# Two weight loads issued from ScalarE's queue, one identity loaded later, and scale tables computed earlier, in an eight-core four-block transformer kernel

## The chip, the cores and the metric

The kernel runs on 8 cores of one Trainium2 chip. Each core works alone on one of eight batch items; no core talks to another. The metric is the device time in microseconds of the slowest of the eight cores.

## The reference, cut to what matters

The reference pushes an activation `x` of shape (8, 112, 256) through four transformer blocks, with a second input `ctx_1024` of shape (8, 375, 256) as the context of the cross attentions. All arithmetic is float32, 16 heads.

- Block L0: causal self attention, residual and layer norm; cross attention over the context, residual and layer norm; a mixture of 8 experts with top-2 routing, residual and layer norm.
- Block L1: self attention and cross attention whose queries, keys, values and probabilities are quantised to 8-bit levels with learned scales `d_q1` to `d_w2`, then a gated feed-forward layer.
- Block L2: causal attention with 64-wide heads, queries from `x`, keys and values from the first 112 context rows.
- Block L3: causal self attention, cross attention, feed-forward layer.

The change touches the very beginning: the self attention of L0,

```python
Q = (q_in @ wq + bq).reshape(Bq, Sq, H, HD)
Kp = (k_in @ wk + bk).reshape(Bq, Sk, H, HD)
scores = jnp.einsum('bqhd,bkhd->bhqk', Q, Kp) / jnp.sqrt(jnp.float32(HD))
```

and a set of small tables that are made from the learned scales and used only from L1 on.

## The kernel before, in words

One core holds its 112 tokens on 112 partitions. There is one program for all eight cores. A list of steps, written out by hand as words (`k0 q0 k1 s0 mx0 ...` for a self attention), is walked by every engine in the same order; each engine issues only its own part of a step and waits on semaphores for the parts of the others. So the position of a step in the list is its position in each engine's queue. TensorE (PE) does projections (`k`, `q`, `v`), scores (`s`), transposes of probabilities (`tp`) and the products with the values (`av`); VectorE (DVE) does the maxima (`mx`), the key masks and the low halves of split numbers; ScalarE (ACT) does exponentials (`ex`) and copies out of PSUM (`kce`, `te`); GpSimd (POOL) does row-wise additions; SyncE (SP) issues every transfer.

**The first steps** (line numbers of the profile): `trx` turns `x` into `hT` with two PE transposes that need `x` and the float32 identity `ident` (L592) and two DVE copies (L1073). `k0` multiplies `hT` with the first half of the key matrix `wk` (L605), and DVE adds the bias and spreads the result into eight masked copies, `keys_self` (L1137), which reads `cols`, an array with all column biases, masks and scales. `q0` multiplies with the query matrix `wq` (L605 again), and ACT adds the bias (L839). `k1` follows on PE, then `s0`: a matmul that puts the causal mask into PSUM (L659, needs the 16-bit `ident16` and `causal16`) and the scores (L672). DVE's maximum is L1174.

**The transfers.** SP issues them one after the other in the order of its list: `x`, `ident`, `wk` (`load(sp, L0_ATTN[1])`), `cols`, `wq` (`load(sp, L0_ATTN[0])`), `ident16`, `causal16`, `identh` (these three on one semaphore, `half_in`, which `s0` awaits at 48), `wv`, the transposed context, the cross attention's key and value matrices, `rows` (15 row vectors broadcast to all 112 partitions, 1680 KB), the output matrix `sa_wo`, and so on; then five small arrays of the router on the semaphore `route_in`, and ten transfers of 1 MB with the experts' weights. `identh`, a float16 identity, has a single reader: DVE's `tile_rows` in step `bt` (L1276) just ahead of the experts.

**The tables.** Step `tables` is seven small DVE instructions (L1024 to L1034) that read only `cols`. ACT and POOL have a wait for it at the same place of the list. It stands among the steps that are filled into L0's self attention, ahead of the first key projection of the context (`kc`, L619, read out by ACT in L847 and by DVE in L1157).

**What follows** near the change: `te` copies turned probabilities (ACT L901, DVE L1201), `wh` and `wo` multiply by `sa_wo` (L743), DVE adds the residual `xb`, which POOL makes from `x` and `rows` (L957, L976), into `x` (L1252), and the layer norm begins (L1043).

Of the kernel before, what the change touches and what calls it, by code (L numbers as in the profile page):

```python
# [209 lines left out]
def network_steps():  # L210
    k0, v0 = context(L0CA)
# [3 lines left out]
    v2 = [[("v2", L2AT, h), ("v2e", L2AT, h)] for h in range(4)]  # L215
    out = attention_steps(L0SA, after=[("cols", None)], fill=[[("tables", None)] + k0[0], k0[1], v0[0]])
    out += attention_steps(L0CA, gap=[v0[1][0], v0[2][0]], after=[v0[1][1], v0[2][1]])
# [72 lines left out]
def network(nc, t, out):  # L290
    plan = Plan()
    steps, key_of = plan.steps, plan.key
    with ExitStack() as ctx:
# [10 lines left out]
        ident, ident16, identh = sb("ident", [128, 128]), sb("ident16", [128, 128], BF16), sb("identh", [128, 128], F16)  # L304
# [31 lines left out]
        weight = {"L0_xattn_router_w": router_w[:]}  # L336
# [176 lines left out]

        def load(sp, name):
            sp.dma_start(weight[name], t[name].rearrange("(k p) n -> p k n", p=128)).then_inc(w_in[name], 16)

# [4 lines left out]
        with nc.Block() as block:  # L521
            @block.sync
            def _(sp):

                sp.dma_start(x[:], t["x"]).then_inc(s["x_in"], 16)
                sp.dma_start(ident[:], t["ident"]).then_inc(s["ident_in"], 16)
                load(sp, L0_ATTN[1])
                sp.dma_start(cols[:], t["cols"]).then_inc(s["cols_in"], 16)
                load(sp, L0_ATTN[0])
                sp.dma_start(ident16[:], t["ident16"]).then_inc(s["half_in"], 16)  # L530
                sp.dma_start(causal16[:], t["causal16"]).then_inc(s["half_in"], 16)
                sp.dma_start(identh[:], t["identh"]).then_inc(s["half_in"], 16)
                load(sp, L0_ATTN[2])
# [12 lines left out]
                             ).then_inc(s["route_in"], 16)  # L546
                sp.dma_start(eb2[:], t["L0_xattn_e_b2"]).then_inc(s["route_in"], 16)
                for i in range(2):
                    sp.dma_start(b1[:, i], t["e_b1T"].rearrange("p e m -> p (e m)")).then_inc(s["route_in"], 16)
# [21 lines left out]
            def _(pe):  # L571
                pe.wait_ge(s["ident_in"], 16)
                for st in steps:
# [55 lines left out]
                    elif kind == "s":  # L629
# [25 lines left out]
                        if L is L0SA and n == 0:  # L655
                            pe.wait_ge(s["half_in"], 16 * 3)
                            pe.wait_ge(s["pad_done"], 1)
# [121 lines left out]
                    elif kind == "bt":  # L779

                        pe.wait_ge(s["route_in"], 80)
                        pe.transpose(to[:, 0:128], b1[:].rearrange("p a j -> p (a j)"), ident[:]).then_inc(s["ring_full"], 1)
# [6 lines left out]
                    elif kind == "rt2":  # L789
                        pe.wait_ge(s["comb_done"], 1)  # L790
                        pe.transpose(to[0:E, 0:T], comb[:], ident[0:T, 0:T]).then_inc(s["ring_full"], 1)
                    elif kind == "rt3":
                        wait_emptied(pe, ("rt2", L.name))
                        pe.wait_ge(s["route_in"], 80)
                        pe.matmul(to[0:T, 0:D], cbT, eb2[:], start=True, stop=True).then_inc(s["ring_full"], 1)

            @block.scalar
            def _(act):

                act.wait_ge(s["pad_done"], 1)  # L800
                act.activation(touched[:], neghalf[:], ACT.Exp)
# [202 lines left out]
            def _(dve):  # L1004
# [10 lines left out]
                for st in steps:  # L1015
# [254 lines left out]
                    elif kind == "bt":  # L1270

                        dve.wait_ge(s["b1_high"], 1)
                        dve.wait_ge(s["half_in"], 16 * 3)
                        dve.tensor_tensor(b1_parts[64:128, :], frm[64:128, 0:128], b1_parts[64:128, :], ALU.subtract
# [26 lines left out]
                    elif kind == "rt1":  # L1301

                        r = rt
                        wait_full(dve, key)
                        dve.wait_ge(s["route_in"], 80)
                        dve.tensor_tensor(lg[:], frm[0:T, 0:E], rb_row[:], ALU.add).then_inc(ring_mark(key), 1)
# [71 lines left out]
```

## Time and profile before

| what | value |
| --- | --- |
| median of 3 runs | 293.72 us (293.35 to 296.14) |
| the profiled execution's own time | 293.8 us |
| span of its slowest core (core 3), first to last instruction | 292.0 us |
| spans of the eight cores | 286.3 to 292.0 us |
| PE busy | 240.4 us, 82% of the span |
| DVE busy | 180.4 us, 62% |
| ACT busy | 139.2 us, 48% |
| POOL busy | 27.1 us, 9% |
| bytes moved | 35.67 MB, mean 122 GB/s |
| chain that ended last | PE 51%, DVE 16%, ACT 15%, issue 12%, DMA 2% |

Busy shares are means over the whole span; the stage that the change touches is the first 30 us. There one reads the chain of waits, the timeline of each engine, the landing times of the transfers, and what the transfer engines moved per microsecond. A line of the timeline gives start and length in us, engine, line, operation, the tiles (result <- operands), the shapes, and in brackets how long the engine had been idle and what released it. "SPq" is SP's queue: its lines are the issue of a transfer, not the transfer.

### The profile page before, as it was taken

What the parts mean: (1) busy time and instruction counts of PE and PEld (TensorE: products, weight loads), DVE (VectorE), ACT (ScalarE), POOL (GpSimd) and SP (SyncE); (2) the same over time, 40 slices, a digit from 0 to 9 for tenths busy, and PEclk for the clock granted to TensorE, in tenths of its full rate; (3) what the DMA queues carried; (4) which work ended last, traced back from release to release, by engine and by line L of the source; (5) the groups of instructions that cost most, each with busy time, mean ns of one, the idle gap of its engine ahead of it and who ended that gap; (6) DMA issues with size and microseconds to landing.
All of it is one profiled execution on the core that took longest, in us unless ns stands there. A gap on an engine that the chain in (4) does not pass through costs nothing.

```text
span 292.0 us, 5239 instructions; the slowest of 8 cores (286.3 to 292.0 us)
## 1 busy us (share of the span) xinstructions
PE 240.4 (82%) x1794; PEld 198.8 (68%) x1794; DVE 180.4 (62%) x469; ACT 139.2 (48%) x405; POOL 27.1 (9%) x68
## 2 busy tenths in 40 slices
PE   0997699849999999974594997998978868799796
PEld 0765478639999999752462786887856545579575
DVE  2456579767678767677658984434563663689510
ACT  2174178525444445367613994426360370378411
POOL 0001200020000000012112440100000001000010
PEclk9999989957999999997568555799999995799759
DMA  6999999995189999996000000000000000000000
GB/s 130 229 211 284 292 295 295 283 272 177 54 268 307 291 309 316 303 320 212 0 2 1 1 3 0 1 2 0 0 2 0 2 1 0 2 1 2 0 2 16
DMA packets 23033, 35.67 MB, mean 122 GB/s; under 512 B 1960, under 2 KB 19568, under 8 KB 22384
## 3 DMA queue, kind: packets, MB, share of 16 engines
q1 hardware_dynamic: 23008, 35.35, 41.9%
q8 instruction: 15, 0.25, 0.3%
q14 instruction: 10, 0.08, 0.1%
HBM read 35.23 MB, written 0.11 MB: 121 GB/s over the span
## 4 chain that ended last, share of the span: by engine, by line
PE 51%; DVE 16%; ACT 15%; issue 12%; POOL 2%; DMA 2%; SPq 1%; DVEq 0%; ACTq 0%; POOLq 0%
PE ring L605 9%; PE ring L764 8%; ACT P L880 8%; PE attn_out L775 7%; PE ring L743 4%; PE turned L687 4%; PE ring L664 4%; ACT P L890 3%; PE attn_out L750 3%; DMA attn_w<-in_L_xattn_sa_wq_dram 2%; ACT P_turned L901 2%; PE attn_out L723 2%; DVE P_turned L1201 2%; PE ring L672 2%; DVE negm L1174 2%
## 5 line engine op out<-in xcount | busy, mean ns | idle before, releaser
L687 PE MATMUL turned<-ident,P 112*125 112x112 f32 (+1 forms) x208 | 41.8, 323 | 5.7 <-ACT P L890 2.8
L687 PEld LDWEIGHTS turned<-ident,P 112*125 112x125 f32 (+1 forms) x208 | 33.1, 207 | 15.6 <-DVE P_turned L1201 5.6
L880 ACT ACTIVATE P<-ring,negm 112x112 f32<-112x112 f32 (+1 forms) x80 | 34.8, 449 | 17.4 <-DVE negm L1174 16.7
L1174 DVE TENSOR_REDUCE negm<-ring 112x1 f32<-112x375 f32 (+1 forms) x44 | 24.5, 561 | 10.8 <-PE ring L672 5.9
L1201 DVE TENSOR_TENSOR P_turned<-turned,P_turned 125x336 f16<-125x336 f32 (+1 forms) x44 | 23.4, 533 | 7.3 <-ACT P_turned L901 7.3
L664 PE MATMUL ring<-keys_context_plain,keys_self 128*112 128x375 f16 x96 | 23.3, 361 | 3.6 <-DVE keys_self L1120 3.5
L764 PEld LDWEIGHTS ring<-hT,late_w 128*128 128x128 f32 x192 | 25.4, 206 | 0.2
L764 PE MATMUL ring<-hT,late_w 128*128 128x112 f32 x192 | 25.1, 288 | 0.0
L981 POOL TENSOR_TENSOR nrm<-nrm,neghalf 112x1 f32<-112x1 f32 x11 | 6.2, 568 | 196.3 <-DVE nrm L1046 196.3
L901 ACT ACTIVATE P_turned<-turned 125x336 f16<-125x336 f32 (+1 forms) x44 | 21.1, 479 | 2.3 <-PE turned L687 2.1
L880 ACT ACTIVATE P<-ring,negm,dmul 112x112 f32<-112x112 f32 (+1 forms) x32 | 17.6, 562 | 6.8 <-POOL negm L989 6.8
L723 PEld LDWEIGHTS attn_out<-values_context,P_turned 125*128 125x128 f16 (+1 forms) x336 | 17.1, 103 | 2.4 <-DVE P_turned L1201 1.2
L723 PE MATMUL attn_out<-values_context,P_turned 125*128 125x16 f16 (+1 forms) x336 | 16.1, 172 | 1.5 <-DVE P_turned L1201 1.0
L880 ACT ACTIVATION_READ_ACCUMULATOR P<-ring,negm 112x1 f32 x80 | 16.9, 211 | 0.0
L605 PEld LDWEIGHTS ring<-hT,late_w 128*128 128x128 f32 x80 | 13.1, 226 | 4.5 <-issue 3.7
L664 PEld LDWEIGHTS ring<-keys_context_plain,keys_self 128*112 128x112 f16 x96 | 11.5, 142 | 6.7 <-issue 3.8
L605 PE MATMUL ring<-hT,late_w 128*128 128x112 f32 x80 | 13.8, 317 | 2.3 <-DVE hT L1071 2.3
L605 PEld LDWEIGHTS ring<-hT,attn_w 128*128 128x128 f32 x56 | 9.4, 241 | 5.4 <-DMA attn_w<-in_L_xattn_sa_wk_dram 1.8
L1206 DVE TENSOR_SCALAR P_turned<-turned 125x336 bf16<-125x336 f32 (+1 forms) x20 | 10.5, 527 | 4.1 <-PE turned L687 3.7
L605 PE MATMUL ring<-hT,attn_w 128*128 128x112 f32 x56 | 10.1, 333 | 3.5 <-DMA attn_w<-in_L_xattn_sa_wk_dram 1.4
L890 ACT ACTIVATE P<-P,rq 112x375 f32<-112x375 f32 (+1 forms) x24 | 12.5, 546 | 0.1
L1172 DVE TENSOR_REDUCE negmax<-ring 112x1 f32<-112x375 f32 (+1 forms) x20 | 11.0, 558 | 2.0 <-PE ring L672 1.5
(184 smaller groups left out, 483.6 us busy)
## 6 DMA issues: line engine op xcount, KB each, us to landing
late_w<-in_L_xattn_e_w_dram SPq DMA_DIRECT2D x12, 1024.0 KB, 14.5
ff_w<-in_L_xattn_e_w_dram SPq DMA_DIRECT2D x2, 1024.0 KB, 15.4
attn_w<-in_L_xattn_e_w_dram SPq DMA_DIRECT2D x2, 1024.0 KB, 11.4
late_w<-in_L_xattn_wkv_dram SPq DMA_DIRECT2D x1, 2048.0 KB, 12.9
ff_w<-in_L_xattn_ff_w_dram SPq DMA_DIRECT2D x1, 2048.0 KB, 12.2
rows<-in_rows_dram SPq DMA_DIRECT2D x1, 1680.0 KB, 17.2
ff_w<-in_L_xattn_ff_w_dram SPq DMA_DIRECT2D x1, 1024.0 KB, 16.2
attn_w<-in_L_xattn_wq_dram SPq DMA_DIRECT2D x1, 1024.0 KB, 12.6
```

The costliest lines, as they stand in the source:

```text
L605: last = pe.matmul(to[:, i * T:(i + 1) * T], wtile(w, kt, c, 128), src[:, kt, :], start=kt == 0, stop=kt == KT - 1)
L664: last = pe.matmul(Sx, qH[:, n, lq, :], kT[:, lk, mt, :], start=i == 0, stop=i == 2)
L687: last = pe.transpose(TP[j % 2][0:w, i * T:(i + 1) * T], P[0:T, j % NP, i * w:(i + 1) * w], ident[0:T, 0:T])
L723: last = pe.matmul(O[half][:, ho * L.hd:(ho + 1) * L.hd], p, v, start=c == 0 and ti == 0, stop=c == L.chunks - 1 and ti == len(terms) - 1)
L743: last = pe.matmul(to[0:T, 0:D], OT[:, kt, :], wtile(L.w["o"], kt, 0, D), start=kt == 0, stop=kt == nk - 1)
L764: last = pe.matmul(to[:, i * T:(i + 1) * T], expert[e][0][:, kt, m * 128:(m + 1) * 128], hT[:, kt, :], start=False, stop=i == GM - 1 and k ...
L775: last = pe.matmul(Y[e % 2][0:T, 0:D], hidS[:, e % 2, m, lh * T:(lh + 1) * T], w2_halves[e % 2][lw][:, m, :], start=m == 0 and i == 0, sto ...
L880: last = act.activation(P[0:T, j % NP, cs], frm[0:T, cs], ACT.Exp, bias=negm[:, j % 4, i:i + 1], scale=scale, accum_out=sums[:, parity(L), ...
L890: last = act.activation(P[0:T, j % NP, cs], P[0:T, j % NP, cs], ACT.Copy, bias=MAGIC, scale=rq[:, j % 4, i:i + 1])
L901: act.activation(PT[0:L.chunk, j % NT, 0:w], TP[j % 2][0:L.chunk, 0:w], ACT.Copy).then_inc(s["tp_hi"], 1)
L1174: dve.tensor_reduce(negm[:, j % 4, 0:L.per], src, AX.X, ALU.max, negate=True).then_inc(s["max_done"], 1)
L1201: ins = dve.tensor_tensor(PT[0:L.chunk, j % NT, w:2 * w], src, PT[0:L.chunk, j % NT, 0:w], ALU.subtract)
```

## The change

The query and key matrices of L0's self attention are issued by ACT at the head of its program instead of by SP, the key matrix first. The transfer of `identh` moves from the eighth place of SP's list to behind the router's three small arrays and counts on `route_in`, so `half_in` is awaited at 32 instead of 48 and `route_in` at 96 instead of 80. The step `tables` moves from the filling of L0's self attention to right behind `cols`, ahead of `k0`.

```diff
-    out = attention_steps(L0SA, after=[("cols", None)], fill=[[("tables", None)] + k0[0], k0[1], v0[0]])
+    out = attention_steps(L0SA, after=[("cols", None), ("tables", None)], fill=[k0[0], k0[1], v0[0]])
...
                 sp.dma_start(x[:], t["x"]).then_inc(s["x_in"], 16)
                 sp.dma_start(ident[:], t["ident"]).then_inc(s["ident_in"], 16)
-                load(sp, L0_ATTN[1])
                 sp.dma_start(cols[:], t["cols"]).then_inc(s["cols_in"], 16)
-                load(sp, L0_ATTN[0])
                 sp.dma_start(ident16[:], t["ident16"]).then_inc(s["half_in"], 16)
                 sp.dma_start(causal16[:], t["causal16"]).then_inc(s["half_in"], 16)
-                sp.dma_start(identh[:], t["identh"]).then_inc(s["half_in"], 16)
                 load(sp, L0_ATTN[2])
...
                 sp.dma_start(eb2[:], t["L0_xattn_e_b2"]).then_inc(s["route_in"], 16)
+                sp.dma_start(identh[:], t["identh"]).then_inc(s["route_in"], 16)
...
-                            pe.wait_ge(s["half_in"], 16 * 3)
+                            pe.wait_ge(s["half_in"], 16 * 2)
...
-                        pe.wait_ge(s["route_in"], 80)
+                        pe.wait_ge(s["route_in"], 96)
...
             def _(act):
 
+                for name in (L0_ATTN[1], L0_ATTN[0]):
+                    load(act, name)
                 act.wait_ge(s["pad_done"], 1)
                 act.activation(touched[:], neghalf[:], ACT.Exp)
...
                         dve.wait_ge(s["b1_high"], 1)
-                        dve.wait_ge(s["half_in"], 16 * 3)
+                        dve.wait_ge(s["route_in"], 96)
```

The other two waits on `route_in` (PE in `rt3`, DVE in `rt1`) go from 80 to 96 in the same way.

## Rows read from the trace of the kernel before

**Rows 1.** Spans and mean granted TensorE clock of three of the eight cores.
```profile
core 3: 292.0 us, clock 0.865
core 6: 286.3 us, clock 0.881
core 7: 291.7 us, clock 0.859
```
**Rows 2.** Chain that ended last, core 3, 0 to 30 us: start, length, what.
```profile
2.62 6.40 DMA attn_w<-in_L_xattn_sa_wq_dram
9.06 2.05 PE ring L605 x8
...
19.79 0.11 DVE dinv L1024
...
20.54 0.58 ACT keys_context_plain L847
```
**Rows 3.** Timeline, core 3, 0 to 12 us: start, length, engine, line.
```profile
0.72 1.28 ACT L801 ACT_TABLE_LOAD   x1 [0.72 <-PEq L1366]
...
1.64 0.42 SPq L515 DMA_DIRECT2D attn_w<-in_L_xattn_sa_wk_dram  x1
...
5.17 0.64 PE L592 MATMUL ring<-ident,x 112*128 112x112 f32 x2 [5.17 <-DMA ident<-in_ident_dram]
...
5.65 0.46 DVE L1073 COPY hT<-ring 128x112 f32<-128x112 f32 x2 [3.34 <-PE ring L592]
...
7.25 1.20 PE L605 MATMUL ring<-hT,attn_w 128*128 128x112 f32 x4 [1.44 <-DMA attn_w<-in_L_xattn_sa_wk_dram]
...
7.31 0.95 SPq L515 DMA_DIRECT2D attn_w<-in_L_xattn_sa_wo_dram  x1
...
8.55 1.15 DVE L1137 SCALAR_TENSOR_TENSOR keys_self<-ring,cols 128x896 f32<-128x896 f32 x1 [2.44 <-PE ring L605]
...
11.27 1.70 PE L672 MATMUL ring<-keys_self,qT 128*112 128x448 f32 x2
```
**Rows 4.** Transfers of core 3: KB each, us from issue to landing.
```profile
attn_w<-in_L_xattn_sa_wk_dram SPq DMA_DIRECT2D x1, 256.0 KB, 5.6
...
attn_w<-in_L_xattn_sa_wo_dram SPq DMA_DIRECT2D x1, 256.0 KB, 17.4
...
cols<-in_cols_dram SPq DMA_DIRECT2D x1, 67.0 KB, 5.3
```
**Rows 5.** Busy by stretch, core 3; the last three columns: PE clock, DMA share, GB/s.
```profile
2.00:3.00 1.00, 0.00 (x0) 0.00 (x0) 0.31 (x1) 0.21 (x2) 0.00 (x0) 1.00 0.55 142
3.00:4.00 1.00, 0.00 (x0) 0.00 (x0) 0.00 (x0) 0.00 (x0) 0.00 (x0) 1.00 1.19 93
...
7.00:8.00 1.00, 0.76 (x3) 0.76 (x4) 0.00 (x0) 0.00 (x0) 0.00 (x0) 1.00 1.03 256
```
**Rows 6.** Waits of ACT, core 3, 0 to 40 us: total, times, longest.
```profile
ACT keys_context_plain L847 <- DVE magic_masked L1034: 0.9, 1, 0.9
```
**Rows 7.** Timeline, core 3, 22 to 35 us.
```profile
24.87 0.72 POOL L976 TENSOR_TENSOR xb<-x,rows 112x256 f32<-112x256 f32 x1
...
26.84 1.34 PE L743 MATMUL ring<-attn_w,OT 128*112 128x256 f32 x4
```
**Rows 8.** Waits of PE for transfers, core 7, from 14 us on.
```profile
PE ring L743 <- DMA attn_w<-in_L_xattn_sa_wo_dram: 0.6, 1, 0.6
```
**Rows 9.** Timeline of DVE, core 3: first layer norm, tile_rows, the norm behind the experts.
```profile
28.68 0.43 DVE L1043 BATCH_NORM_STATS2 stats<-x 112x6 f32<-112x256 f32 x1
...
60.63 0.19 DVE L1276 TENSOR_TENSOR tile_rows<-identh 128x64 f16<-128x64 f16 x1
...
122.43 0.43 DVE L1043 BATCH_NORM_STATS2 stats<-x 112x6 f32<-112x256 f32 x1
```
**Rows 10.** Timeline of DVE, core 5: the same two layer norms.
```profile
26.85 0.43 DVE L1043 BATCH_NORM_STATS2 stats<-x 112x6 f32<-112x256 f32 x1
...
120.79 0.43 DVE L1043 BATCH_NORM_STATS2 stats<-x 112x6 f32<-112x256 f32 x1
```

More of the change, by code:

```diff
@@ L512, in scores_in, with load @@
             return L.per * L.keys
-        def load(sp, name):
-            sp.dma_start(weight[name], t[name].rearrange("(k p) n -> p k n", p=128)).then_inc(w_in[name], 16)
+        def load(eng, name):
+            eng.dma_start(weight[name], t[name].rearrange("(k p) n -> p k n", p=128)).then_inc(w_in[name], 16)
         def load_expert(sp, e):
@@ L793, in _ @@
                         wait_emptied(pe, ("rt2", L.name))
-                        pe.wait_ge(s["route_in"], 80)
+                        pe.wait_ge(s["route_in"], 96)
                         pe.matmul(to[0:T, 0:D], cbT, eb2[:], start=True, stop=True).then_inc(s["ring_full"], 1)
@@ L1304, in _ @@
                         wait_full(dve, key)
-                        dve.wait_ge(s["route_in"], 80)
+                        dve.wait_ge(s["route_in"], 96)
                         dve.tensor_tensor(lg[:], frm[0:T, 0:E], rb_row[:], ALU.add).then_inc(ring_mark(key), 1)
```

## The prediction, made before the changed kernel was run

> **What bounds the kernel now.** I first read the spans of the cores, because the time is that of the slowest: core 3 with 292.0 us, core 7 0.3 us behind it [rows 1]. The profiled execution took 293.8 us, 1.8 us more than its longest span; it lies 0.1 us above the median of 293.72, so I sum against it and carry the sum to the median.
>
> Then the chain of waits at the start. Until 9.06 us it is one transfer: the query matrix, issued at 2.62, takes 6.40 us, and PE starts `q0` and `k1`, 2.05 us together, when it has landed [rows 2]. The timeline shows the same for the key matrix: `hT` is finished at 5.65 + 0.46 = 6.11, and PE idles until 7.25, when `wk` lands [rows 3]. So on core 3 two transfers hold up PE. With `hT` at 6.11 and both matrices there, `k0`, `q0`, `k1` would run back to back, 1.20 + 2.05 = 3.25 us, and end at 9.36 instead of 11.11. That is the ceiling of this part: 1.75 us.
>
> Further down the chain stand the tables: they begin at 19.79, and ACT's first read of the context keys follows only at 20.54 [rows 2]. The waits say it from ACT's side: it idles 0.9 us for the last table, though it needs none for that read [rows 6].
>
> Does a microsecond at the start reach the end? Core 5 comes to the first layer norm 28.68 - 26.85 = 1.83 us ahead of core 3, and to the norm behind the experts still 122.43 - 120.79 = 1.64 us ahead [rows 9, 10]. So about nine tenths of an early gain survive the attention and the experts. Between them and the end the cores differ by more than that, and the granted clock goes with it: core 6 ends at 286.3 with a mean of 0.881, core 3 at 292.0 with 0.865 [rows 1].
>
> **The two matrices.** SP's issue of `wk` was third, at 1.64 [rows 3]. ACT's first instruction stands at 0.72 [rows 3], so I take `wk` to be issued at about 0.73 and `wq` one issue (0.42) and a gap later, at about 1.2: 0.9 and 1.4 us earlier. ACT's table load (1.28) moves behind the two issues, to about 1.6 to 2.9; ACT has nothing else until `q0` is done, so it costs nothing, and would cost at most its 0.9 us of delay if it had.
>
> What matters is the landing. Upper bound of the gain: the times from issue to landing stay as they are. Then `wk` lands at 0.73 + 5.6 = 6.3 [rows 4], `wq` at 1.2 + 6.4 = 7.6 [rows 2], PE runs from about 6.35 without a hole and ends `k1` at 9.6: 1.5 us earlier. Lower bound: the transfer engines are the limit, and two queues share them evenly. Then ident, of 176 KB with `x`, waits for as many bytes of weights, 176 KB at 93 GB/s [rows 5], 1.9 us; and `wq`, which had 112 + 64 + 256 + 67 + 256 = 755 KB up to its own end in one queue, completes when two equal shares of 512 KB have passed, 269 KB more at 256 GB/s [rows 5], 1.05 us later, which puts the end of `k1` 1.05 us later than now. I take a gain of 0.9 us, nearer the upper end: in the stretch from 2 to 3 us the engines are busy 0.55 of the time and move 142 GB/s, and from 3 to 4 us they are over-full with only 93 GB/s, against 256 later [rows 5]. That is a stretch in which packets are slow, not one in which bytes are many, and a second queue that starts a microsecond earlier lets the slow starts of several tensors overlap.
>
> A rule of the Trainium skill speaks against this value. In "DMA: Bandwidth & Descriptors", section "Issuing engines are not separate DMA queues", it says that transfers started by several engines run on the same 16 engines and interleave, and that this saves only the time of issuing. By that rule this part would be worth nothing, since 142 to 256 GB/s show engines at work; the sum would then be the tables' 0.75 us alone. The row at 2 to 3 us, with 45% of the engines' time unused, agrees with the rule only from 3 us on.
>
> **What SP loses.** `cols`, `ident16` and `causal16` are issued earlier, since one or two issues of about 0.47 us ahead of them are gone. `causal16` and `ident16` are awaited only by `s0`, which comes behind 2.05 us of `q0` and `k1`. `identh` is read at 60.63 [rows 9]; it is issued at about 19 us, behind arrays whose neighbours need up to 17.4 us to land [rows 4], so some 24 us are left. The waits at 96 instead of 80 add nothing for the same reason. If that cover were gone it would cost its landing on DVE ahead of the experts.
>
> **The tables at the start.** DVE now makes them behind `cols` and ahead of the key copies. `cols` was issued right behind `wk`, at 1.64 + 0.47 = 2.1 [rows 3], and landed at 2.1 + 5.3 = 7.4 [rows 4]; issued at 1.64 it lands at 6.9 at the same latency. The seven instructions took 0.75 us [rows 2] and so end at 7.7 (8.2 without the earlier issue). The key copies need `k0`, which ends at 7.6 in the upper case, take 1.15 [rows 3], and end at 8.9 to 9.3. The scores start behind `k1`, at 9.6 or later. So the tables cost nothing there: `q0` and `k1` hide them, with 0.3 us to spare in the tightest case; without that cover they would cost up to 0.75. ACT waits for the tables ahead of `q0`'s bias, due after 8.5: no cost. POOL sits in its wait for `rows` until 24 us anyway.
>
> **The tables' old place.** ACT's read can start when PE has finished the context keys' projection, right where the tables began, so up to 20.54 - 19.79 = 0.75 us of the chain goes [rows 2]. Next late is `te1`'s copy on ACT, which then waits for the same ACT instruction. I take 0.75.
>
> **What takes over.** On core 3 the sum is 0.9 + 0.75 = 1.65 us. But `sa_wo` lands at 7.31 + 17.4 = 24.7, and PE uses it at 26.84 [rows 3, 4, 7]: 2.1 us of slack, of which 1.65 go. On core 7, only 0.3 us shorter, the slack is already used up: PE waits 0.6 us for `sa_wo` [rows 8]. There the whole gain becomes wait, except for what `sa_wo` itself lands earlier. That transfer is issued behind thirteen others on the same engines; it moves by the time that the transfers as a whole start earlier, between 0 and the 0.9 us of `wk`'s issue: I take 0.5. POOL's `xb` ends at 25.6 [rows 7] and leaves some 2.6 us until the addition ahead of the norm at 28.68 [rows 9], more than the gain. So core 3 would end at 290.4 and core 7 at 291.2, and the slowest falls from 292.0 to 291.2 (0.8) when core 7 is as unlucky, to about 290.5 (1.5) when no core is. Middle: **1.1 us**, 292.6 against the median.
>
> **The rivals.**
> 1. *The landings don't move*: ACT's queue only shares the engines, or the table load of 1.28 us runs ahead of the two issues, so that `wk` goes out at 2.05 and `wq` at 2.5, about as now. What is left is the tables' 0.75 less what `sa_wo` takes: 0.6 us, 293.1. For it: DMA share of 1.19 and 1.03 [rows 5]. Against it: the issues are really at 0.73 if the program order holds.
> 2. *The start is slower*: even sharing, as in the lower bound. `wq` lands 1.05 us later and the tables give back 0.75 at best; on a core where `cols` lands late the key copies lose the rest of the tables' 0.75. Between +0.3 and +1.1: 294.0 to 294.8. It decides from the point where `wq` lands after 9.1 + 0.75 = 9.8 us. "DMA: Bandwidth & Descriptors", section "Queues, rings and completion order", gives this mechanism a name: each engine takes turns between queues, packet by packet. No row of one queue shows it.
> 3. *The clock is dealt anew*: every stretch at half clock shifts against the work, and the slow cores end like core 6, 286.3 + 1.8 = 288.1, or half way, 290.
> 4. *The clock is dealt worse*: a slow core gains another such stretch, as in the longest run of 296.14; with the change 297.
>
> **How the numbers follow.** Forecast 0.50 (291.9 to 293.3 by itself), rival 1 0.19, rival 2 0.15, rival 3 0.11, rival 4 0.05. Predicted is the likeliest, 292.6 us. The range from 290.8 to 294.5 takes in forecast, rivals 1 and 2, and leaves out 3 and 4, 0.16. Faster by over 1%, about what a measurement of this kernel can tell from no change (under 290.8), is rival 3, 0.11; slower by over 1% (over 296.7) is rival 4, 0.05; the rest, 0.84, lies within 1%.
>
> **What would show it.** Right: issues of `wk` and `wq` on ACT's queue near 0.7 and 1.2; PE's idle time ahead of `k0` and `q0` gone or moved to ident; `k1` ending near 10.2; no wait of L847 for a table; a wait of L743 for `sa_wo` on more cores than one. Wrong: ident landing after 6 us, `wq` after 9 us, or DVE's tables running into the scores' start.

## The result, and the profile after

The changed kernel takes 291.86 us in the median against 293.71 of before, measured beside it: a ratio of 0.9946, 95% interval 0.9923 to 0.997, or 0.9 to 2.3 us less. The same kernel once more, in another comparison, gave 292.47 us and 0.9978 (0.9956 to 1.0). The first lies just under the lower edge of the forecast's own 291.9 to 293.3, the second inside it; both lie inside the range of 290.8 to 294.5 and within 1% of no change.

The slowest of eight cores is a rough measure for so little, so a second number goes through this text: the mean of the eight spans, averaged over runs. Runs in the slower state, in which the cores of one die show a lower clock, are left out of it. It is 289.54 us for before (112 runs, standard error 0.05) and 287.84 for the changed kernel (27 runs, 0.11): **1.70 us less in the mean core**. The time itself, over the same runs, falls from 293.24 to 292.08, 1.16 us. The gap between the two is a point of its own below: part of the 1.70 is the clock's.

Spans and mean granted TensorE clock of three cores after (against [rows 1]; core 1 is the slowest now):

```profile
core 1: 289.4 us, clock 0.863
...
core 4: 285.5 us, clock 0.880
...
core 7: 289.2 us, clock 0.864
```

The timeline of core 3 after, 0 to 12 us, answers to [rows 3]. Lines of PE have numbers lower by two: L590 is the old L592, L603 the old L605, L741 the old L743.

```profile
0.73 0.47 ACTq L515 DMA_DIRECT2D attn_w<-in_L_xattn_sa_wk_dram  x1
...
1.23 0.48 ACTq L515 DMA_DIRECT2D attn_w<-in_L_xattn_sa_wq_dram  x1
...
1.74 1.28 ACT L801 ACT_TABLE_LOAD   x1 [1.74 <-issue]
...
5.24 0.63 PE L590 MATMUL ring<-ident,x 112*128 112x112 f32 x2 [5.24 <-DMA ident<-in_ident_dram]
...
5.72 0.46 DVE L1073 COPY hT<-ring 128x112 f32<-128x112 f32 x2 [3.41 <-PE ring L590]
...
6.14 2.88 PE L603 MATMUL ring<-hT,attn_w 128*128 128x112 f32 x12 [0.27 <-DVE hT L1073]
6.37 1.00 SPq L515 DMA_DIRECT2D attn_w<-in_L_xattn_sa_wo_dram  x1
6.84 0.20 DVE L1024 RECIPROCAL dinv<-cols 128x8 f32<-128x8 f32 x1 [0.65 <-DMA cols<-in_cols_dram]
...
7.48 0.17 DVE L1034 TENSOR_SCALAR magic_masked<-cols 128x8 f32<-128x8 f32 x1
7.56 1.14 DVE L1137 SCALAR_TENSOR_TENSOR keys_self<-ring,cols 128x896 f32<-128x896 f32 x1
...
11.03 0.62 DVE L1174 TENSOR_REDUCE negm<-ring 112x4 f32<-112x448 f32 x1 [0.82 <-PE ring L670]
```

The two weights go out at 0.73 and 1.23, the table load behind them. PE runs `k0`, `q0` and `k1` as one group of 12 matmuls with no hole, 6.14 to 9.02; before it waited 1.44 us ahead of `k0` and then for `wq`, and `k1` ended at 11.11. What PE waits for now is `ident`. The tables stand between `cols` and the key copies.

Busy by stretch of core 3 after, columns as in [rows 5]: from 3 to 4 us the one queue moved 93 GB/s, the two move 354.

```profile
2.00:3.00 1.00, 0.00 (x0) 0.00 (x0) 0.32 (x1) 1.00 (x1) 0.00 (x0) 1.00 0.45 125
3.00:4.00 1.00, 0.00 (x0) 0.00 (x0) 0.00 (x0) 0.23 (x2) 0.00 (x0) 1.00 1.23 354
```

Transfers of core 3 after (against [rows 4]; KB each, us from issue to landing):

```profile
attn_w<-in_L_xattn_sa_wk_dram ACTq DMA_DIRECT2D x1, 256.0 KB, 4.3
attn_w<-in_L_xattn_sa_wq_dram ACTq DMA_DIRECT2D x1, 256.0 KB, 5.4
attn_w<-in_L_xattn_sa_wo_dram SPq DMA_DIRECT2D x1, 256.0 KB, 16.1
...
cols<-in_cols_dram SPq DMA_DIRECT2D x1, 67.0 KB, 5.2
ident<-in_ident_dram SPq DMA_DIRECT2D x1, 64.0 KB, 4.0
```

Timeline of core 3 after, 15 to 21 us: the context keys' read (against the chain of [rows 2] and the wait of [rows 6]).

```profile
16.97 0.58 ACT L847 ACTIVATE keys_context_plain<-ring,cols 128x375 f16<-128x375 f32 x1 [0.32 <-PE ring L617]
```

ACT reads the context keys at 16.97 instead of 20.54, released by PE and no longer by a table. The wait that was feared shows on one core of eight, in the waits of core 1 (against [rows 8]):

```profile
PE ring L741 <- DMA attn_w<-in_L_xattn_sa_wo_dram: 0.8, 1, 0.8
```

### The profile page after: what moved, and what is told of

Its sections match the earlier page's. It is cut to its first block, busy times and chain, and to the rows that moved or that the text cites. A ratio compares the mean times of both kernels' runs of the same rounds, so it can differ in the third digit from the quotient of the medians.

```text
span 289.4 us, 5237 instructions; the slowest of 8 cores (285.5 to 289.4 us)
## 1 busy us (share of the span) xinstructions
PE 237.8 (82%) x1794; PEld 197.7 (68%) x1794; DVE 180.5 (62%) x469; ACT 139.1 (48%) x405; POOL 27.2 (9%) x68
## 4 chain that ended last, share of the span: by engine, by line
PE 50%; DVE 14%; ACT 13%; issue 12%; DMA 7%; POOL 2%; SPq 2%; ACTq 0%; DVEq 0%; POOLq 0%
PE ring L762 11%; ACT P L880 8%; PE ring L603 7%; PE attn_out L773 7%; DMA attn_w<-in_L_xattn_sa_wo_dram 7%; PE ring L741 5%; PE turned L685 4%; ACT P L890 3%; PE ring L662 3%; PE attn_out L748 3%; DVE keys_self L1120 2%; DVE negm L1174 2%; ACT P_turned L901 2%; PE attn_out L721 2%; PE ring L624 2%
## 5 line engine op out<-in xcount | busy, mean ns | idle before, releaser
L662 PE MATMUL ring<-keys_context_plain,keys_self 128*112 128x375 f16 x96 | 20.9, 330 | 4.7 <-DVE keys_self L1120 3.5
L603 PEld LDWEIGHTS ring<-hT,late_w 128*128 128x128 f32 x80 | 12.6, 219 | 5.0 <-issue 4.3
L603 PE MATMUL ring<-hT,late_w 128*128 128x112 f32 x80 | 13.4, 310 | 2.9 <-DVE hT L1071 2.9
L662 PEld LDWEIGHTS ring<-keys_context_plain,keys_self 128*112 128x112 f16 x96 | 10.4, 130 | 7.1 <-issue 3.8
L852 ACT ACTIVATE values_context<-ring 125x256 f16<-125x256 f32 x6 | 2.3, 386 | 20.8 <-PE ring L624 20.8
L773 PE MATMUL attn_out<-keys_self,hid 128*112 128x256 f16 x64 | 11.8, 273 | 0.4 <-DVE hid L1286 0.4
```

What stands on the lines that cost most here:

```text
L603: last = pe.matmul(to[:, i * T:(i + 1) * T], wtile(w, kt, c, 128), src[:, kt, :], start=kt == 0, stop=kt == KT - 1)
L662: last = pe.matmul(Sx, qH[:, n, lq, :], kT[:, lk, mt, :], start=i == 0, stop=i == 2)
L773: last = pe.matmul(Y[e % 2][0:T, 0:D], hidS[:, e % 2, m, lh * T:(lh + 1) * T], w2_halves[e % 2][lw][:, m, :], start=m == 0 and i == 0, sto ...
```

## The experiments

Each variant was profiled once on all eight cores and timed in several rounds beside the kernel before. The table has the start of six marks in us from the span's start, each the mean of eight cores of one profile; then the mean of the eight spans over all its runs, less that of before (289.54); the same at equal half-clock time, which is explained below the table; and the ratio of times. Two profiles of the same kernel differ by 0.3 to 0.7 us in a mark, so a smaller difference between two single profiles tells nothing by itself; where a wait is listed on every core, or an interval within one core repeats, less can be told.

| variant | `k0` | key copies | first max | context keys | first norm | norm behind experts | mean span | at equal half-clock time | ratio of times (95%) |
| --- | --- | --- | --- | --- | --- | --- | --- | --- | --- |
| before | 6.28 | 7.63 | 11.89 | 18.76 | 27.35 | 121.58 | 0 | 0 | 1 |
| before again (`r0_before`) | 5.75 | 7.07 | 11.40 | 18.27 | 26.91 | 120.97 | +0.2 | 0.0 | 1.0017 (0.9989 to 1.0046) |
| changed | 6.07 | 7.43 | 10.91 | 17.12 | 25.56 | 119.97 | -1.8 | -1.0 | 0.9946 (0.9923 to 0.997) |
| changed again (`r1_after`) | 5.74 | 7.06 | 10.40 | 16.44 | 24.97 | 119.45 | -1.5 | -1.1 | 0.9978 (0.9956 to 1.0) |
| weights alone (`e1_weights_only`) | 5.59 | 6.95 | 10.34 | 17.31 | 25.80 | 120.18 | -1.1 | -1.1 | 0.9974 (0.9948 to 0.9999) |
| tables alone (`e2_tables_only`) | 5.86 | 7.11 | 11.31 | 17.61 | 25.95 | 119.84 | -1.4 | -0.4 | 0.9983 (0.9949 to 1.0017) |
| one queue (`e3_one_queue`) | 5.92 | 8.34 | 11.77 | 18.22 | 26.60 | 120.48 | -1.0 | -0.1 | 1.0001 (0.9973 to 1.0029) |
| `ident` first on ACT (`e4_heads_first`) | 6.04 | 7.93 | 11.39 | 17.90 | 26.29 | 120.27 | -1.3 | -0.4 | 1.0001 (0.9963 to 1.0039) |
| `sa_wo` earlier (`e5_wo_first`) | 5.88 | 7.30 | 10.62 | 16.88 | 25.61 | 119.50 | -1.6 | -1.1 | 0.9982 (0.9951 to 1.0012) |
| tables behind `k1` (`e6_tables_behind_k1`) | 5.62 | 7.12 | 10.65 | 16.85 | 25.27 | 119.25 | -1.7 | -1.6 | 0.9957 (0.9927 to 0.9987) |
| halves (`e8_halves`) | 4.77 | 7.14 | 11.01 | 17.43 | 26.05 | 119.99 | -1.4 | -0.9 | 1.0004 (0.9972 to 1.0037) |
| `identh` in its old place (`e10_identh_stays`) | 5.91 | 7.36 | 10.77 | 17.01 | 25.51 | 119.52 | -1.8 | -1.1 | 0.9968 (0.9936 to 1.0001) |
| halves, `cols` early (`e11_halves_cols_early`) | 4.62 | 5.91 | 11.37 | 17.63 | 26.22 | 120.30 | -1.3 | -0.7 | 0.9985 (0.9956 to 1.0014) |
| the same, `sa_wo` earlier (`e12_halves_cols_wo`) | 4.62 | 5.91 | 11.45 | 17.79 | 26.55 | 120.25 | -0.9 | -0.7 | 0.9984 (0.9959 to 1.001) |

Standard errors of the mean spans lie between 0.14 and 0.29 us. They also carry the granted clock (in the runs with the tables alone its mean is 0.870, with the weights alone 0.864, before 0.865), so the marks are trusted first. The column behind them is an estimate that takes the clock out: a core stands at half clock for twice (1 - mean clock) of its span, 78.1 us before in the mean, and a straight line through the spans of all cores of before gives 0.31 us of span for each us of it. Its standard errors are 0.06 to 0.13 us, as far as one line holds for every stretch. Landing times below are the start of the issue plus the time to landing, as means over the eight cores.

**The weights alone.** The tables stay in L0's filling, and `identh` in its old place (cut of the edit against the changed kernel).

```diff
-    out = attention_steps(L0SA, after=[("cols", None), ("tables", None)], fill=[k0[0], k0[1], v0[0]])
+    out = attention_steps(L0SA, after=[("cols", None)], fill=[[("tables", None)] + k0[0], k0[1], v0[0]])
```

> Only the two weight loads move to ACT's queue; the tables and the 16-bit identity stay where they were before. Marks are start times averaged over the eight cores of the profile: first maximum (L1174) 11.9 us before and 10.9 after the whole change, first read of the context keys (L847) 18.8 and 17.1, first layer norm (L1043) 27.4 and 25.6. My theory (loads and tables are separate terms that add): first maximum at 10.9, context keys at 17.8, first norm at 26.3, time 0.9 us below before. Rival (ACT's queue only shares the engines, the tables gave all): first maximum at 11.9, time as before. Rival (the loads gave all, the tables nothing): first norm at 25.6, time 1.6 us below before.

PE's matmuls wait for neither `wk` nor `wq` on any core, but for `ident`, and `L847` waits for a table as before. The first maximum comes at 10.34, and the interval from there to the context keys is 6.97 us, as before (6.87 in both profiles). So the weights' part is a gain at the start alone, and survives to a mean span 1.1 us shorter, at equal half-clock time too. The two parts by themselves come to a little more than the whole (at the first norm 1.3 and 1.2 us ahead of the mean of the two profiles of before, 27.13, against 1.9 for the changed kernel), within the scatter of profiles.

**The tables alone.** All transfers as before; only the step moves.

> Only the scale tables move ahead of the first keys; all loads are as before. My theory: first maximum as before, 11.9 us (the tables end before the key matrix product does), or up to 0.2 later on cores where cols lands late; context keys at 18.1, first norm at 26.6, time 0.7 us below before. Rival (the tables delay the first key copies by their 0.65 us and give the same back later): first maximum at 12.5, context keys at 18.8, time as before.

The interval from the first maximum to the context keys is 6.30 instead of 6.87 us. The two waits for `wk` and `wq` are still there, and under their cover the tables now wait for `cols`. Waits of core 7 of this run (total, times, longest):

```profile
PE ring L605 <- DMA attn_w<-in_L_xattn_sa_wk_dram: 2.2, 1, 2.2
...
DVE dinv L1024 <- DMA cols<-in_cols_dram: 2.1, 1, 2.1
```

The first maximum at 11.31 left a doubt: 0.6 us earlier than before with the same transfers. The control at the end answers it.

**One queue.** The new order of the transfers, all issued by SP.

```diff
                 sp.dma_start(ident[:], t["ident"]).then_inc(s["ident_in"], 16)
+                load(sp, L0_ATTN[1])
+                load(sp, L0_ATTN[0])
                 sp.dma_start(cols[:], t["cols"]).then_inc(s["cols_in"], 16)
...
-                for name in (L0_ATTN[1], L0_ATTN[0]):
-                    load(act, name)
```

> The whole change, but all loads stay in SP's queue, in the order x, ident, key matrix, query matrix, cols, ident16, causal16, and so on: same early places, no second queue. Theory (the second queue itself gives the gain, since slow first packets of several tensors overlap): the query matrix is issued at 2.1 instead of 1.2 and lands 0.5 to 0.9 us later than after the change, PE waits for it again, first maximum at 11.5 to 11.8, but ident lands a microsecond earlier (x at 2.9, ident at 3 to 4.5); time 0.4 to 0.8 us above the changed kernel. Rival (the order of the transfers is what counts, the engines being the limit either way): first maximum at 10.9 or earlier, since x and ident no longer share with the weights; time as the changed kernel or below.

`wq` lands at 7.24 in the mean, against 7.76 in the two profiles of before and 5.88 in the two of the changed kernel; `cols`, now issued at 2.62, lands at 7.60 against 6.65 and 6.38. Timeline of core 6 of this run:

```profile
5.81 3.09 PE L605 MATMUL ring<-hT,attn_w 128*128 128x112 f32 x12 [1.91 <-DMA attn_w<-in_L_xattn_sa_wk_dram]
...
7.69 0.20 DVE L1024 RECIPROCAL dinv<-cols 128x8 f32<-128x8 f32 x1 [3.46 <-DMA cols<-in_cols_dram]
...
8.40 2.20 DVE L1137 SCALAR_TENSOR_TENSOR keys_self<-ring,cols 128x896 f32<-128x896 f32 x2
8.58 0.35 ACT L839 ACTIVATE qT<-ring,cols 128x112 f32<-128x112 f32 x1 [6.03 <-DVE magic_masked L1034]
9.75 0.59 PE L659 MATMUL ring<-causal,ident 112*112 112x448 bf16 x1 [0.85 <-DVE keys_self L1137]
```

PE still waits for `wk`, but no longer between `k0` and `q0` on this core: in the mean `k1` ends at 9.34, against 9.86 in the two profiles of before and 8.79 in the two of the changed kernel. So the order alone gives PE about half of the gain. DVE loses it again: it waits 3.46 us for `cols`, the tables, from 7.69 until the copies start at 8.40, then stand ahead of key copies that are due, ACT's query bias waits for the last table, and PE for the key copies. `s0` starts 0.35 us behind the end of `k1` in the mean, where in both profiles of before it starts 0.21 ahead of it, and the first maximum, 11.77, is no earlier than before. What the second queue gives, then, is that the weights come early without pushing `cols` back. The run does not part the queue from the tables: one queue with the tables behind `k1` was not run, and without the 0.56 us of `s0` its first maximum would be at 11.2 (an estimate from these numbers), half way to the changed kernel's 10.66. Behind the first maximum this run keeps its gain at first (context keys 6.45 us later instead of 6.87), but of the 1.0 us in its mean span only 0.1 is left at equal half-clock time.

**`ident` first on ACT's queue**, then `wq`; SP issues `x`, `wk`, `cols`.

> The whole change, but SP issues x and then the key matrix, and ACT issues ident and then the query matrix, so that both small arrays stand at the head of a queue. In the changed kernel PE no longer waits for a weight, but for ident on all cores (until 4.6 to 5.7 us, mean 5.1). Theory: ident shares with nothing larger than x, lands at about 3.0, hT is there at 4.0, and the first keys wait for the key matrix (issued at 1.2, landing at about 5.2): first maximum at 10.5, 0.4 us before the changed kernel, time 0.3 us below it. Rival (the transfer engines' slow start sets it, whatever the order): hT as late as in the changed kernel, first maximum at 10.9, same time. Rival on the other side: the key matrix, issued half a microsecond later, lands after 6 us, first maximum at 11.3, time 0.4 us above the changed kernel.

The transposes start at 3.64 in the mean (changed kernel: 5.16), but then PE waits for `wk` on all eight cores, 0.4 to 3.3 us, and the tables 1.5 to 3.7 us for `cols`. The key copies come half a microsecond later than in the changed kernel (7.93), and the time gains nothing: the head start of `ident` came out of `wk` and `cols`, and here too the tables stand ahead of late key copies.

**The changed kernel again, `sa_wo` earlier, the tables behind `k1`, and column halves.** In the second, `sa_wo` is issued ahead of `rows`, so that it can't be the next bound. In the third, the seven table instructions come between the two key projections, where nothing can wait for them at the first key copies. In the fourth, `wk` and `wq` come in two halves with semaphores of their own, and each projection waits for its half.

```diff
+                load(sp, L0_ATTN[3])
                 sp.dma_start(rows[:], t["rows"]).then_inc(s["rows_in"], 16)
```

```diff
+    out = attention_steps(L0SA, after=[("cols", None)], fill=[k0[0], k0[1], v0[0]])
+    out.insert(out.index(("k", L0SA, 1)) + 1, ("tables", None))
```

```diff
+        def load_half(eng, name, h):
+            ns = slice(h * 128, (h + 1) * 128)
+            eng.dma_start(weight[name][:, :, ns], t[name].rearrange("(k p) n -> p k n", p=128)[:, :, ns]).then_inc(half_of[name][h], 16)
...
+                act.dma_start(ident[:], t["ident"]).then_inc(s["ident_in"], 16)
+                load_half(act, L0_ATTN[0], 0)
+                act.dma_start(cols[:], t["cols"]).then_inc(s["cols_in"], 16)
+                load_half(act, L0_ATTN[0], 1)
```

> The changed kernel again, for the scatter of the marks from one profile to the next. Means over the eight cores so far: transposes start (L590) at 5.2 us, first keys product at 6.1, first maximum 10.9, context keys 17.1, first norm 25.6. Kernels whose weights share with x and ident (changed kernel, and the two loads alone) had the transposes at 5.2 and 4.7, those where they do not (before, tables alone, one queue, x and ident at the head of two queues) at 3.9, 3.8, 3.8, 3.6. Theory (sharing delays ident): transposes at 4.6 to 5.2 here again, first maximum 10.4 to 11.0, time 1.0 to 1.8 us below before. Rival (it was chance): transposes at 3.9.

> The changed kernel, with the output matrix sa_wo issued ahead of rows instead of behind it. Theory of the prediction (sa_wo takes over as the bound): no core waits for sa_wo any more, and the time falls by the wait of the slowest cores, 0.3 to 0.6 us. Rival (only one core in eight waits for it, 0.8 us, so it bounds hardly anything): first norm at 25.4 to 25.6, time as the changed kernel within 0.2 us. Rival on the other side: rows, 256 KB later, lands a microsecond later, and the residual of POOL becomes the wait ahead of the first norm, 0.3 us later.

> The changed kernel, with the tables one place further back: behind the second key copies, ahead of the first maximum, where DVE idles 0.5 to 1.1 us. In the changed kernel the first key copies start 1.36 us after the first keys product, against 1.36 with the two loads alone and 1.35 before (means), so the tables cost on average nothing there, but up to 0.5 on a core where cols lands late. My theory: nothing to be had, first maximum within 0.2 us of the changed kernel's, context keys as there, same time. Rival (the tables ahead of the first keys delay the scores, as 10.9 against 10.3 with the loads alone hints): first maximum 0.4 us earlier at the same hT, context keys 0.4 us earlier, time 0.4 us below the changed kernel.

> An attempt to beat both: x, then the two halves of the key matrix from SP, ident, first half of the query matrix, cols, second half from ACT; the tables behind the second key copies; all else as changed. The first keys then need 304 to 432 KB of transfers instead of 432 to 500, the first query 128 KB instead of 256. Theory (bytes ahead of the first products are the bound): transposes at 3.7, first keys product at 5.0, first maximum at 9.9 to 10.2, time 0.7 us below the changed kernel. Rival (a fixed slow start of about 5.5 us for any weight, whatever its size): first keys product at 5.8 to 6.1, first maximum at 10.7 to 11, time as the changed kernel. Rival on the other side: packets of 512 B are slower, cols lands later, key copies at 7.8, first maximum at 11.2.

The repeat puts the first maximum at 10.40 and shows no wait for `sa_wo` on any core. The tables behind `k1` give the same marks and mean span as at the start (-1.7 against -1.8 and -1.5), so up to the marks they cost nothing where the change puts them. PE waits 0.2 and 0.6 us for `wq` on two cores of that run, so the weights are not far from being late.

With `sa_wo` ahead of `rows`, no core waits for `sa_wo`, and the mean span is no shorter. Its place in the queue is paid by `rows`. Timeline of core 0 of that run:

```profile
22.75 1.83 PE L741 MATMUL ring<-attn_w,OT 128*112 128x256 f32 x4
...
24.46 0.72 POOL L957 TENSOR_TENSOR rows<-rows 112x256 f32<-112x256 f32 x1 [24.02 <-DMA rows<-in_rows_dram]
25.26 0.72 POOL L976 TENSOR_TENSOR xb<-x,rows 112x256 f32<-112x256 f32 x1
26.08 0.42 DVE L1252 TENSOR_TENSOR x<-ring,xb 112x256 f32<-112x256 f32 x1 [2.80 <-POOL xb L976]
```

The product with `sa_wo` is finished at 24.58, but `rows` came so late that POOL ends `xb` at 25.98 and DVE adds it only then. Four of the eight cores wait for POOL in this place; in the profiles of before and of the changed kernel, none of sixteen each does.

The halves let `k0` start at 4.77, but `cols`, third on ACT's queue, lands so late that the key copies wait for it on seven cores, 1.8 to 3.2 us. Waits of core 3 of that run:

```profile
ACT qT L850 <- DMA cols<-in_cols_dram: 3.6, 1, 3.6
...
DVE keys_self L1148 <- DMA cols<-in_cols_dram: 2.9, 1, 2.9
```

**`identh` in its old place; halves with `cols` early; the same with `sa_wo` earlier.** The first undoes the move of the 16-bit identity. In the other two ACT issues `ident`, `cols` and the two halves of `wq`, SP `x` and the two halves of `wk`, and the tables stand behind `k1`.

```diff
                 sp.dma_start(causal16[:], t["causal16"]).then_inc(s["half_in"], 16)
+                sp.dma_start(identh[:], t["identh"]).then_inc(s["half_in"], 16)
...
-                sp.dma_start(identh[:], t["identh"]).then_inc(s["route_in"], 16)
```

```diff
+                act.dma_start(ident[:], t["ident"]).then_inc(s["ident_in"], 16)
+                act.dma_start(cols[:], t["cols"]).then_inc(s["cols_in"], 16)
+                load_half(act, L0_ATTN[0], 0)
+                load_half(act, L0_ATTN[0], 1)
```

> The changed kernel, except that the 16-bit identity for the experts keeps its eighth place in SyncE's list and its old semaphore. Theory (its move is worth nothing, because its one reader comes at 60 us and its 32 KB are little beside the megabytes behind it): everything as in the changed kernel, in means over the eight cores: first maximum at 10.4 to 10.9 us, context keys at 16.4 to 17.1, first norm at 25.0 to 25.6, mean span 287.7 to 288.1, so 1.4 to 1.8 us below before. Rival (three transfers instead of two on the semaphore that the scores await, and one more issue ahead of the value matrix): scores and with them the first maximum 0.3 us or more later, mean span 288.1 to 288.5.

> The kernel with the two matrices loaded in column halves (each projection step waits for its own half), but with the column table right behind the float32 identity and ahead of the query matrix on ScalarE's queue; SyncE issues x and the two halves of the key matrix. The tables are made behind the second key projection. Theory (the late column table, landing at about 7 us, was all that held the halves back): first keys at about 4.8 us in the mean of the cores, key copies at 6.0 to 6.4 instead of 7.1, first maximum 9.6 to 10.2 instead of 11.0, mean span 287.0 to 287.5, so about 0.7 below the changed kernel, and the time 0.3 to 0.7 below it unless single cores wait for the output matrix. Rival (the start has a fixed sum: what is moved ahead pushes another array back by as much): the first query half lands later than the key copies begin, PE waits 0.5 us or more for it, first maximum 10.6 to 11.0, mean span 288.0 to 288.3.

> As the run with halves and an early column table, and the output matrix of the first attention issued ahead of the 1680 KB of row vectors. Theory (behind an earlier start the output matrix would be the next bound on the unlucky cores): the same marks up to the context keys, no wait of the output projection for its matrix on any core, first norm 0.1 to 0.3 us earlier in the mean and up to 1 us on the latest core, time 0.2 to 0.5 below the run without this edit. Rival (the output matrix lands in time anyway, as one core in sixteen of the changed kernel's profiles suggests): no difference over 0.2 us in any mark, or the addition of the row vectors on GpSimd becomes late by up to 0.5 us.

`identh` is worth nothing: all marks as in the changed kernel. With the halves and an early `cols`, the key copies come at 5.91, 1.3 us earlier than in the changed kernel, as the theory had it, and the rival is right about the rest: `q0` waits for its half on all eight cores, 0.7 to 2.6 us, and the first maximum is at 11.37. Waits of core 5 of that run:

```profile
PE ring L612 <- DMA attn_w<-in_L_xattn_sa_wq_dram: 2.6, 1, 2.6
PE ring L750 <- DMA attn_w<-in_L_xattn_sa_wo_dram: 1.3, 1, 1.3
```

A half of `wq`, 128 KB, needs 5.9 us in the mean from issue to landing; in the changed kernel the whole matrix needed 4.7. It stands on a queue with little in it, beside SP's queue, which fills up meanwhile. With `sa_wo` earlier on top, the wait for `sa_wo` goes and `rows` takes its place (DVE waits 1.6, 2.9 and 1.9 us for POOL's `xb` on cores 2, 3 and 4): the rival's outcome, larger than it said.

**The kernel before once more.**

> The kernel before once more, as a control: a second profile of all eight cores and a comparison of the kernel with itself. Theory (the gain of 0.6 us at the first maximum in the run with the tables alone, whose transfers are those of before, was scatter between executions): first maximum 11.3 to 11.6 us in the mean of the cores, so that two weights on ScalarE's queue are worth 0.6 to 0.9 us there; ratio 1 within 0.3%; the interval from the first maximum to the context keys again 6.8 to 7.0. Rival (the tables' move or the identity's does something at the start too): first maximum 11.8 to 12.0 as in the first profile, so that the weights are worth 1.2 us.

Its first maximum lies at 11.40, so 0.5 us between two profiles of the same kernel is scatter, and the doubt about the tables alone (11.31) falls with it. The interval from the first maximum to the context keys is again 6.87. The kernel against itself gives 1.0017 (0.9989 to 1.0046), which is the scale for the other ratios.

No variant beats the changed kernel's time by more than its uncertainty. The tables behind `k1` measure the same in time and mean span; at equal half-clock time they stand half a microsecond lower (-1.6), which no mark up to the norm behind the experts explains; whether it is a gain stays open.

## Why the prediction was right, and where its sum was not

**The two matrices: right, 0.9 us forecast, 1.0 measured.** Over two profiles each, the first maximum falls from 11.64 to 10.66 us, while the tables' move shows nothing there beyond the scatter. (The sign "`k1` ending near 10.2" was worked out for core 3, the latest of the eight before: there it ends at 9.02 instead of 11.11, in the mean of the cores at 8.79 instead of 9.86.) `wk` lands 1.26 us earlier in the mean (5.97 to 4.71) and `wq` 1.88 (7.76 to 5.88); issues moved 0.9 and 1.4. Sharing between the queues, the lower bound's mechanism, is real as well: `ident` lands 1.14 us later (3.81 to 4.95) where 1.9 were allowed for, and only because of that `k0` starts no earlier (6.02 and 5.91). The gain is all in `q0` and `k1`, which no longer wait. So the value was right as a net of two effects of about a microsecond each. The argument for it, slow starts that overlap, fits what the engines moved: from 3 to 5 us the transfers of a core move 310 GB/s in the mean of the two profiles, against 148 before and 197 with one queue in the new order, so the 1.19 of DMA share at 93 GB/s in [rows 5] was not a limit of bytes. But it was only half of the account. "PE's idle time gone or moved to ident" came true in the second form.

The Trainium skill's rule that transfers issued by several engines share the same 16 engines and save issuing time only ("DMA: Bandwidth & Descriptors", section "Issuing engines are not separate DMA queues") agrees with one half of this: something else paid, `ident`. The other half goes beyond it. The issues came 0.9 and 1.4 us earlier, not small beside transfers of 4.3 and 5.1 us, and the transfers themselves took 0.35 and 0.47 us less from issue to landing. How much of the 310 GB/s comes from the earlier issues and how much from two queues at once, no run parts. The prediction read the rule as "worth nothing", which is more than it says.

**The tables: right.** 0.75 us forecast; the interval from the first maximum to the context keys falls from 6.87 to between 6.04 and 6.26 in the five profiles with the changed kernel's start, 6.19 in the mean: 0.68. At the start they cost nothing in any mark, as the run with the tables behind `k1` shows. Whether the 0.68 us reach the end is less clear: alone, the tables are worth 0.4 us at equal half-clock time, and the changed kernel there gains no more than the weights alone (-1.0 and -1.1 against -1.1), though with the tables behind `k1` it is -1.6. What that cover is worth shows in the run with one queue, where `cols` lands 1.2 us later than in the changed kernel (7.60 against 6.38): key copies at 8.34, and nothing of the time gained.

**`identh` and the waits: right**, nothing in any mark.

**What takes over: wrong, and this is the step that mis-sized the sum.** It let `sa_wo` come 0.5 us earlier and capped the unlucky core's gain there, so that 1.65 became 1.1. In fact everything in SP's queue moved with the start: the value matrix lands 1.24 us earlier (10.22 to 8.98) and `sa_wo` 1.03 (23.34 to 22.31). PE's product with it starts 1.64 us earlier (24.92 to 23.28), so the slack between the two shrank by 0.61 us (1.59 to 0.98) where the sum had 1.15, and cores that wait for it are as rare as before: two of sixteen in the two profiles of before (0.6 and 0.4 us), one of sixteen after (0.8). "A wait on more cores than one" did not come. At the first norm, behind the place of the cap, the mean core is 1.87 us earlier, and the latest core of a profile 2.0 (28.68 and 27.34 before, 26.67 and 25.33 after). The cap was still near: as the runs with `sa_wo` moved ahead show, the next bound is `sa_wo` and `rows` together, 1936 KB in one queue, and moving one past the other only exchanges the waits.

**Why the time fell by less than the mean core.** The slowest core stands 1.88 us above the mean of the eight before and 2.41 after. The clock is dealt differently. Every core of the two profiles of before has one or two stretches of 3.4 us at half clock (1.2 of 2.4 GHz) between 23 and 39 us, 19 in all; of sixteen cores after, none has two, and two have none, cores 4 and 6 of the first profile. Windows of core 4 and core 0 after, 26 to 30 us (busy times of PE, PE's loads, DVE, ACT, POOL; granted clock, DMA share, GB/s):

```profile
26.00:30.00 4.00, 2.67 (x15) 1.79 (x14) 1.98 (x7) 0.85 (x3) 2.00 (x3) 1.00 0.99 312
...
26.00:30.00 4.00, 3.23 (x13) 2.19 (x11) 1.24 (x4) 0.77 (x2) 1.99 (x3) 0.77 1.05 384
```

Core 4 went through at full clock and ends 2.3 us ahead of core 0, though 0.4 us behind it at the first norm. Such escapes lower the mean and leave the slowest where it is: over all runs the slowest core has the same mean clock before and after (0.858), and its span falls from 291.42 to 290.25, 1.17 us. The mean core spends 78.1 us at half clock before and 76.1 after, which by the line below the table is 0.64 of its 1.70 us; 1.06 us (standard error 0.05) are left at equal half-clock time. So the two measures agree on 1.1 to 1.2 us, and the rest of the mean core's gain goes with the clock. That is the forecast's 1.1, but not on its road: the sum without the cap, 1.65, is there at the first norm (1.87) and still at the norm behind the experts (1.57), and what falls short of it at the end seems to be lost behind that norm, not at `sa_wo`. The marks carry the clock too, so this is not shown, and no run here traces it. Rivals 3 and 4 thought of the clock in the right way, but of a size (half to all of a core's 5.7 us, for all slow cores at once) that no run showed: the mean granted clock over all runs is 0.865 before and 0.868 after. Why the changed start lets some cores escape is open; no run here tells it.

**The other rivals.** The landings did move (rival 1 is out: PE waits for neither weight on any core). The start was not slower (rival 2 is out), but its mechanism is the 1.14 us of `ident`. The median of 291.86, and the pooled difference of 1.16 us, lie close to the 1.1 of the forecast; part of that is luck, since a cap that did not act was replaced by a loss that was not foreseen.

## What to carry to other kernels

At the start of a kernel, list for each engine which array ends its first wait, and weigh a reordering by what it pushes back as much as by what it brings forward: here every array put ahead came out of another one (`ident`, `cols`, `wq`, `rows` in turn), and the use of a second engine's idle queue gained most, about 1 us for two weights. Small work that fills a gap ahead of a critical instruction is worth moving to where its engine waits anyway (0.7 us here), as long as the array that it reads isn't itself late there. For effects of half a per cent on eight cores, compare intervals inside a core, and means over cores at equal half-clock time: the time of the slowest is too rough, and a bare mean over the cores takes in the clock (0.6 of 1.7 us here).

## What the runs showed that was not expected

- A second queue slows the small arrays on the first. `ident`, 64 KB behind 112 KB of `x`, lost 1.14 us to 512 KB of weights; `x` itself 1.0 us (2.9 to 3.9 in the mean). With `ident` on ACT's queue and `x` on SP's, and halves of the weights behind each, the transposes started at 3.56. That agrees with engines that take turns between queues packet by packet (the Trainium skill, "DMA: Bandwidth & Descriptors", section "Queues, rings and completion order"): being first on a short queue beats being second on a long one.
- What is gained in the first 20 us arrives nearly whole at 120 us: 0.98 us at the first maximum, 1.74 with the tables at the context keys, 1.57 at the norm behind the experts (two profiles each). At the end it is 1.06 us at equal half-clock time; a microsecond more or less at half clock goes with 0.31 us of a core's span.
- ScalarE's table load (1.28 us) is free at the start: it moved from 0.72 to 1.74 and nothing waited for it.
